# The second attention's turned outputs: a ScalarE copy and a GpSimd division in place of VectorE's normalisation

## The chip, the cores and the metric

The kernel runs on one core of a Trainium2 chip. The metric is the device time of one execution in microseconds (us). TensorE (PE) does the matmuls and the transposes, VectorE (DVE) reductions and elementwise work, ScalarE (ACT) exponentials and copies, GpSimd (POOL) small elementwise work from SBUF, and SyncE (SP) issues the DMAs. Matmul results land in PSUM, which has eight banks.

## The reference, cut to what matters

Four blocks with layer norms and residuals around them act on x of 2 x 1024 x 128: a causal attention with 16 heads of 8, a mixture of experts, a second attention without a mask, and a routed block on 64 chosen tokens per batch. The change concerns the second attention alone:

```
scores = jnp.einsum('bqhd,bkhd->bhqk', q, k)
attn = jax.nn.softmax(scores, axis=-1)
ctx = jnp.einsum('bhqk,bkhd->bqhd', attn, v)
return ctx.reshape(B, S, HIDDEN) @ Wo.T + bo
```

## The kernel before, in words

An attention (`attend`, L is 0 for the first and 1 for the second) works on `NG` = 8 groups n of four heads, one batch having four groups. For each group there are two passes over the scores.

The first pass finds the row maxima. It has 32 **jobs** per group. A job is two matmuls of PE (`first_job`, line L1358) that fill a pair of PSUM banks with 128 x 1024 scores, and one VectorE reduction (`row_max`, L1063) that reads the pair. There are two such pairs, banks 0-1 and 2-3. All things that go through them stand in one list, `Plan.line`, whose entries use the pairs in turn (`bank_of`). The entries are jobs, two transposed maxima per group (`max0`, `max1`; PE L1426, VectorE copy L1075) and two **turned outputs** per group (`out0`, `out1`). The semaphore `filled` counts what PE has written of the list, `taken` what VectorE has read. PE may write entry p when entry p-2, which had the same pair, is taken (`taken_before`).

The second pass has 16 **steps** s per group, eight for each half of the 1024 queries. In a step PE multiplies keys by queries twice (`scores`, L1383, two matmuls each), ScalarE takes four exponentials of 128 x 512 (L807), and PE multiplies them by the values, extended by a column of ones that gives the softmax's denominator (L1411). These scores use three other banks, the products with the values another one. After the last step of a half, ScalarE copies the product to the SBUF tile `OS` (`copy_out`, L796).

PE's queue is written out by hand. In a step it does: scores, a job, half of the values of the step before, scores, a job, the other half of the values. The jobs beside group n's steps 3 to 15 belong to group n+1. At the end of step 2 PE transposes `OS` of the group before into the pair that is next in the list (`out_rows`, L1435; this is `out1` of group n-1). At the end of step 9 it does so for `out0` of group n. VectorE then takes the turned output from PSUM (`normalise`, L1082 and L1084): a reciprocal of the 16 denominators of each row, and a multiplication of 128 x 128 that writes the tile `Y`. After a group's jobs 15 and 31 VectorE merges two tiles of maxima (L1069); GpSimd splits the result in three parts (`split_max`, L603 to L609), from which PE makes `max0` and `max1`.

In the last group there are no jobs from step 3 on. The first batch's part of `Y` is transposed at step 4 (`turn_y`, L1476), the second batch's after the attention, followed by the output projection (L1484), a layer norm (VectorE L960 and L963, GpSimd L549 to L558, ScalarE L743) and the routed block.

Of the kernel before, what the change touches and what calls it, by code (L numbers as in the profile page):

```python
# [22 lines left out]
ALU = mybir.AluOpType  # L23
# [9 lines left out]
G = 4  # L33
# [28 lines left out]
class Plan:  # L62
# [4 lines left out]
    def __init__(self, causal):  # L67
# [46 lines left out]
        self.all = len(line)  # L114

# [54 lines left out]
    def ends(self, what):  # L170

        return what in (("out0", NG - 1), ("out1", NG - 1), ("out1", NG - 2) if self.causal else ("max1", NG - 1))

# [139 lines left out]
def build(nc, a, out):  # L313
    ctx = ExitStack()
    with ctx:
# [68 lines left out]
        rden = sb("rden", [P, 2, 16])  # L384

# [154 lines left out]
        def _(pool):  # L540
# [26 lines left out]
            def post(name, more):  # L567
                for chunks in (range(2), range(2, CHUNKS)):
                    for half in range(1 + more):
                        for c in chunks:  # L570
                            inv_std(name, c, half)
# [13 lines left out]

            def split_max(L):
# [32 lines left out]
            constants = ((zeros[:, :], 0.0), (TK[:, :, :, :], 1.0), (Vx[:, :, :, :, :], 1.0),  # L619
# [91 lines left out]
            post("post2", True)  # L711
# [21 lines left out]
        def _(act):  # L733
# [56 lines left out]
            def attend(L, plan):  # L790
# [25 lines left out]
                copy_out(1, plan.n * NG)  # L816

# [137 lines left out]
        def _(dve):  # L955
# [98 lines left out]
            def attend(L, plan, beside_first, before_last, after_last):  # L1054
                taken, filled = sem(f"taken{L}"), sem(f"filled{L}")

                def row_max(n, jj):
# [7 lines left out]
                        .then_inc(taken, 1)  # L1065
# [6 lines left out]
                def copy_max(n, qh):  # L1072
# [3 lines left out]
                        .then_inc(taken, 1)  # L1076
# [19 lines left out]
                for n in range(NG):  # L1096
                    for s in range(plan.n):
# [12 lines left out]
                normalise(NG - 1, 1)  # L1110
# [200 lines left out]
        def _(pe):  # L1311
# [29 lines left out]
            def attend(L, plan, beside_first):  # L1341
# [3 lines left out]
                def first_job(n, jj):  # L1345
# [75 lines left out]
                def max_rows(n, qh):  # L1421

                    what = (f"max{qh}", n)
                    pe.wait_ge(taken, plan.taken_before(what))
                    pe.wait_ge(sem(f"max3_{L}"), 8 * n + 4 * qh + 4)
# [3 lines left out]
                def out_rows(n, qh):  # L1429

                    what = (f"out{qh}", n)
                    pe.wait_ge(taken, plan.taken_before(what))
                    pe.wait_ge(sem(f"out_copied{L}"), 2 * n + qh + 1)
# [56 lines left out]
            def beside_last(L, s):  # L1490
                if s == TURN_AT[L]:
                    pe.wait_ge(sem(f"taken{L}"), PLANS[L].place[("out1", NG - 2) if L == 0 else ("max1", NG - 1)])
                    turn_y(L, 0)
# [645 lines left out]
```

## Time and profile before

| What | Value |
|---|---|
| median of 3 runs | 883.0 us (879.91 to 884.33) |
| the profiled execution's own time | 882.73 us |
| its span, first to last instruction | 881.0 us |
| second attention, steady part | about 500 to 756 us of the span |
| end of the attention, before the output projection | about 797 to 802 us |
| granted clock of TensorE, mean | 0.919 of full |

Times within the profile are counted from the span's start. The execution's own time is 1.7 us longer than its span. The steady part repeats from half to half of a group's queries, every 19.6 us; one group is two halves.

### The profile page before, as it was taken

Reading aid. Unit: us, or ns where it says so; the run is one execution under the profiler, and the core shown is the slowest. Engines: PE = TensorE matmul, PEld = TensorE weight load, DVE = VectorE, ACT = ScalarE, POOL = GpSimd, SP = SyncE. Lnnn points to the kernel's source line nnn. Section 1 sums busy time; section 2 is a strip of 40 time slices with the busy share of each in tenths; the row PEclk is TensorE's granted clock in tenths of the full one; section 3 lists DMA queues with packets and bytes.
Section 4 is the critical chain, followed back from the end, with each engine's and each line's share of the span. In section 5 each row is a group of like instructions: output and inputs, shape, how many; then the busy total and the mean of one; then the engine's idle time right before and its main releaser. Section 6 shows DMA issues by size and latency. Waiting matters only on the chain.

```text
span 881.0 us, 17680 instructions
## 1 busy us (share of the span) xinstructions
PE 719.4 (82%) x7091; PEld 282.1 (32%) x7097; DVE 697.1 (79%) x1207; ACT 578.9 (66%) x1123; POOL 143.6 (16%) x298
## 2 busy tenths in 40 slices
PE   4764899999999986768767999999999999985464
PEld 4431443334333433433422222222222222323353
DVE  7568877977797557498679999999999999784556
ACT  1132577677767675667733899899999898894141
POOL 5223000000000115243133000000000000013403
PEclk9975899999999999798966999999999999998587
DMA  9392010111010000000443010101001000000001
GB/s 281 105 267 85 3 40 17 26 39 40 13 29 3 4 2 1 0 1 1 169 88 140 3 38 3 39 4 38 22 20 39 2 3 4 3 1 1 1 1 48
DMA packets 25550, 35.68 MB, mean 41 GB/s; under 512 B 5705, under 2 KB 12580, under 8 KB 25124
## 3 DMA queue, kind: packets, MB, share of 16 engines
q1 hardware_dynamic: 25468, 34.55, 14.3%
q8 instruction: 56, 0.92, 0.4%
q14 instruction: 26, 0.21, 0.1%
HBM read 20.52 MB, written 14.02 MB: 39 GB/s over the span
## 4 chain that ended last, share of the span: by engine, by line
PE 45%; DVE 32%; ACT 9%; POOL 6%; issue 4%; DMA 2%; SPq 1%; POOLq 0%; ACTq 0%; another core or an unknown queue 0%; DVEq 0%
PE ps L1411 15%; DVE nmax L1063 12%; DVE nmax_far L1063 10%; PE ps L1383 10%; PE ps L1358 6%; ACT probs L807 4%; PE ps L1328 2%; PE ps L1435 1%; POOL rstd L554 1%; ACT OS L796 1%; PE ps L1392 1%; DVE bn L960 1%; DMA OS<-masks_in 1%; PE ps L1484 1%; PE ps L1525 1%
## 5 line engine op out<-in xcount | busy, mean ns | idle before, releaser
L807 ACT ACTIVATE probs<-ps 128x512 f32<-128x512 f32 (+1 forms) x832 | 437.9, 579 | 129.7 <-PE ps L1383 66.9
L1063 DVE TENSOR_REDUCE nmax<-ps 128x2 f32<-128x1024 f32 (+3 forms) x256 | 283.3, 1118 | 33.8 <-PE ps L1364 22.0
L1411 PE MATMUL ps<-probs,Vx 128*9 128x256 f32 x3328 | 249.9, 376 | 8.9 <-ACT OS L796 7.6
L1063 DVE TENSOR_REDUCE nmax_far<-ps 128x2 f32<-128x1024 f32 (+2 forms) x192 | 207.9, 1083 | 8.0 <-PE ps L1358 6.8
L1358 PE MATMUL ps<-TK,TQ 48*128 48x512 bf16 (+3 forms) x896 | 168.0, 379 | 35.8 <-DVE nmax L1063 18.1
L1383 PE MATMUL ps<-TQ,TK 51*128 51x512 bf16 (+3 forms) x896 | 161.1, 368 | 7.8 <-ACT probs L807 3.8
L1383 PEld LDWEIGHTS ps<-TQ,TK 51*128 51x128 bf16 x896 | 41.3, 93 | 167.4 <-ACT probs L807 149.2
L1411 PEld LDWEIGHTS ps<-probs,Vx 128*9 128x9 f32 x3328 | 51.7, 89 | 126.5 <-issue 63.3
L603 POOL TENSOR_TENSOR nmax<-nmax,zeros 128x16 bf16<-128x16 f32 x32 | 7.0, 220 | 480.2 <-DVE nmax L1069 412.5
L1358 PEld LDWEIGHTS ps<-TK,TQ 48*128 48x128 bf16 x896 | 44.8, 96 | 83.1 <-DVE nmax L1063 42.2
L1364 PE MATMUL ps<-half_bf 64*128 64x128 bf16 x512 | 37.3, 230 | 0.0
L554 POOL TENSOR_TENSOR rstd<-veps,neg_half 128x4 f32<-128x4 f32 x32 | 33.4, 1043 | 1.6
L783 ACT ACTIVATE arena<-full 128x1024 bf16<-128x1024 f32 x8 | 8.5, 1057 | 37.9 <-DVE full L1051 37.8
L1328 PE MATMUL ps<-XNT,wqk 128*128 128x512 f32 x40 | 25.8, 797 | 9.3 <-ACT XNT L769 8.0
L1392 PE MATMUL ps<-half_bf 64*128 64x128 bf16 (+1 forms) x384 | 31.0, 239 | 0.0
L1364 PEld LDWEIGHTS ps<-half_bf 64*128 64x128 bf16 x512 | 25.8, 102 | 9.2 <-issue 2.1
L880 ACT ACTIVATE arena<-ps 88x512 bf16<-88x512 f32 x44 | 23.7, 595 | 6.9 <-PE ps L1622 6.8
L549 POOL TENSOR_SCALAR veps<-mv 128x4 f32<-128x4 f32 x32 | 9.3, 290 | 109.9 <-DVE mv L963 109.1
L1315 PE MATMUL ps<-ident,XN 128*128 128x128 f32 x48 | 9.9, 353 | 20.9 <-DMA OS<-masks_in 12.9
L743 ACT ACTIVATE TMP<-ps,shift,rstd 128x128 f32<-128x128 f32 x28 | 10.4, 458 | 23.6 <-POOL shift L558 23.6
L1219 DVE TENSOR_TENSOR arena<-XNT,ps 128x512 bf16<-128x512 f32 x22 | 14.8, 678 | 13.5 <-PE ps L1588 11.1
L970 DVE TENSOR_SCALAR XN<-X,mv,rstd 128x128 f32<-128x128 f32 x40 | 21.6, 813 | 3.0 <-POOL rstd L554 3.0
(226 smaller groups left out, 787.9 us busy)
## 6 DMA issues: line engine op xcount, KB each, us to landing
stack<-arena SPq DMA_DIRECT2D x8, 768.0 KB, 3.9
TQ<-stack SPq DMA_DIRECT2D x32, 192.0 KB, 3.6
TK<-stack SPq DMA_DIRECT2D x32, 192.0 KB, 4.4
stack<-arena SPq DMA_DIRECT2D x8, 512.0 KB, 4.0
stack<-arena SPq DMA_DIRECT2D x8, 256.0 KB, 2.6
arena<-down_in SPq DMA_DIRECT2D x1, 1536.0 KB, 6.5
X<-x_in SPq DMA_DIRECT2D x2, 512.0 KB, 5.3
TMP<-rope_in SPq DMA_DIRECT2D x1, 1024.0 KB, 9.4
```

Of the source, the lines that this page charges most:

```text
L554: pool.tensor_tensor(rstd[:, t], veps[:, t], neg_half[:, t], ALU.pow).then_inc(done, 1)
L807: act.activation(probs[:, s % 2, j, 0:width], ps[:, second_bank(L, n, s, j), 0:width], ACT.Exp, scale=SCALE).then_inc(exps, 1)
L880: ins = act.activation(hrelu[n % SLOTS][:, k, :], src[0:HH, :], ACT.Relu)
L970: dve.tensor_scalar(dst[:, i, :], src(c, t), mv[:, i, 0:1], rstd[:, i:i + 1], ALU.subtract, ALU.mult).then_inc(sem("normed_" + group(name, ...
L1063: dve.tensor_reduce((nmax, nmax_far)[half][:, par, qt // 4, :, col], ps[:, at:at + 2, 0:plan.keys(jj)], AX.X, ALU.max, negate=True)\
L1219: dve.tensor_tensor(xsT[u % SLOTS], XNT[:, CW * c:CW * c + CW], bank(SPREAD_BANK[u % 2]), ALU.mult)\
L1328: ins = pe.matmul(ps[:, at + 2 * r + c, :], wqk[L][:, side, r, :], XNT[:, T * b + CW * c:T * b + CW * c + CW], start=True, stop=True)
L1358: ins = pe.matmul(ps[:, at + e, 0:keys], TQ[rows, buf, pair, P * qt:P * qt + P], TK[rows, buf, pair, 512 * half:512 * half + keys], start= ...
L1364: ins = pe.matmul(ps[:, at + e, keys - P:keys], half_bf[rows, x, 0:P], half_bf[rows, x, P:2 * P], start=False, stop=(x == 1))
L1383: ins = pe.matmul(ps[:, second_bank(L, n, s, 2 * pair + e), off:off + 512 - c0], TK[rows, buf, pair, P * kt:P * kt + P], TQ[rows, buf, pai ...
L1392: ins = pe.matmul(ps[:, second_bank(L, n, s, 2 * pair + e), 0:P * blocks], half_bf[rows, x, 0:P], half_bf[rows, x, 2 * P:(2 + blocks) * P] ...
L1411: ins = pe.matmul(ps[32 * j:32 * j + VW, VALUE_BANK, q0:q1], Vx[:, n, kt, j, :], probs[:, s % 2, j, off:off + q1 - q0], start=(first and p ...
```

## The change

In the second attention alone (L = 1) VectorE no longer takes the turned outputs. ScalarE copies the 16 x 9 useful columns of a turned output from PSUM to a new tile `rows` (`copy_rows`). For `out1` of the group before, the copy stands in ScalarE's queue behind the second of the four exponentials of step 3. For `out0` it stands behind the second exponential of step 10. The last one stands at the end. GpSimd then does the division (`divide_rows`): the denominators to the power -1, with a tile `neg_one` of exponents, and the multiplication into `Y`. Its calls stand between the splits of the maxima, one output late, and the last three behind them.

The rule for the two bank pairs changes with it. An entry that VectorE takes now also counts the outputs behind it in the list as taken (`taken_by`), and PE waits with the entry two places behind an output until ScalarE has copied it (`outs_before`, `rows_copied`).

```
+    def taken_by(self, what):
+        after = self.place[what] + 1
+        while not self.causal and after < self.all and self.line[after][0][:3] == "out":
+            after += 1
+        return after - self.place[what]
+
+    def outs_before(self, what):
+        at = self.place[what] - (1 if self.ends(what) else 2)
+        if self.causal or at < 0 or self.line[at][0][:3] != "out":
+            return 0
+        return sum(w[0][:3] == "out" for w in self.line[:at + 1])
...
+            def divide_rows(n, qh):
+                pool.wait_ge(sem("rows_copied"), 2 * n + qh + 1)
+                pool.tensor_tensor(rden[:, qh, :], rows[:, qh, :, DH], neg_one[:, :], ALU.pow).then_inc(sem("rden1"), 1)
+                pool.wait_ge(sem("rden1"), 2 * n + qh + 1)
+                pool.tensor_tensor(Y[:, 4 * qh:4 * qh + 4, n, :].rearrange("p k (j d) -> p k j d", j=G),
+                                   rows[:, qh, :, 0:DH].rearrange("p (k j) d -> p k j d", j=G),
+                                   rden[:, qh, :].rearrange("p (k j) -> p k j", j=G).unsqueeze(3)
+                                   .to_broadcast([P, 4, G, DH]), ALU.mult).then_inc(sem("rows_divided"), 1)
...
+                        if L and n > 1 - qh:
+                            divide_rows(n - 2 + qh, 1 - qh)
...
+                def copy_rows(n, qh):
+                    what = (f"out{qh}", n)
+                    act.wait_ge(sem("filled1"), plan.place[what] + 1)
+                    if n:
+                        act.wait_ge(sem("rows_divided"), 2 * n + qh - 1)
+                    act.activation(rows[:, qh], bank(plan.bank_of(what)).rearrange("p (x v) -> p x v", v=32)[:, :, 0:VW],
+                                   ACT.Copy).then_inc(sem("rows_copied"), 1)
...
+                            if L and j == 1 and s == 3 and n:
+                                copy_rows(n - 1, 1)
+                            if L and j == 1 and s == plan.half + 2:
+                                copy_rows(n, 0)
...
+                if L:
+                    copy_rows(NG - 1, 1)
...
                             for what, m in plan.turned(n, s):
-                            (copy_max if what[:3] == "max" else normalise)(m, int(what[3]))
+                            if what[:3] == "max":
+                                copy_max(m, int(what[3]))
+                            elif L == 0:
+                                normalise(m, int(what[3]))
...
+                    if plan.outs_before(what):
+                        pe.wait_ge(sem("rows_copied"), plan.outs_before(what))
...
             pe.wait_ge(sem("taken1"), PLANS[1].all)
+            pe.wait_ge(sem("compared"), KT)
+            pe.wait_ge(sem("tied"), KT)
+            pe.wait_ge(sem("rows_divided"), 2 * NG)
             turn_y(1, 2)
```

PE's queue keeps its rows; only waits are added. Around the first `out1` (that of group 0, turned at the end of group 1's step 2) the rows of the changed kernel, with the semaphores that each waits for, are these. L1437 are scores, L1412 is a job, L1465 the values, L1493 the transposes of the output.

```order
L1493 MATMUL ps<-ident,OS 128x128 [waits out_copied1,taken1]
L1493 MATMUL ps<-ident,OS 128x128 x3
L1437 MATMUL ps<-TQ,TK 128x512 [waits exp1]
L1437 MATMUL ps<-TQ,TK 128x512
L1412 MATMUL ps<-TK,TQ 128x512 [waits taken1,loaded12]
L1412 MATMUL ps<-TK,TQ 128x512
L1465 MATMUL ps<-probs,Vx 9x256 [waits exp1]
L1465 MATMUL ps<-probs,Vx 9x256 x3
L1437 MATMUL ps<-TQ,TK 128x512 [waits exp1]
L1437 MATMUL ps<-TQ,TK 128x512
L1412 MATMUL ps<-TK,TQ 128x512 [waits rows_copied,taken1]
L1412 MATMUL ps<-TK,TQ 128x512
```

Only one thing is new there: the second job behind the transposes waits for `rows_copied`, which ScalarE sets, where before it waited for `taken1` alone.

ScalarE's queue of the changed kernel in the last two groups: L849 are exponentials, L829 the copies to `OS`, L837 the copies of turned outputs, L877 the copies behind `turn_y`.

```order
L849 ACTIVATE probs<-ps 128x512 x26
L829 ACTIVATE OS<-ps 128x512
L849 ACTIVATE probs<-ps 128x512 x10
L837 ACTIVATE rows<-ps 128x144
L849 ACTIVATE probs<-ps 128x512 x22
L829 ACTIVATE OS<-ps 128x512
L849 ACTIVATE probs<-ps 128x512 x6
L837 ACTIVATE rows<-ps 128x144
L849 ACTIVATE probs<-ps 128x512 x22
L829 ACTIVATE OS<-ps 128x512
L837 ACTIVATE rows<-ps 128x144
L877 ACTIVATE YT<-ps 128x512 x2
```

In the kernel before, the exponentials between two copies to `OS` stood in one unbroken piece of 32. Now each such piece is cut once by a copy of 128 x 144, and at the end a copy stands between the last `OS` and the copies to `YT`.

GpSimd's queue of the changed kernel at the end of the attention: L609 is the power, L611 the multiplication, L566 to L575 are the layer norm's small steps.

```order
L566 TENSOR_SCALAR veps<-mv 128x4 [waits norm_stats_a]
L571 TENSOR_TENSOR rstd<-veps,neg_half 128x4 [waits norm_rstd_a]
L566 TENSOR_SCALAR veps<-mv 128x4 [waits norm_stats_a]
L571 TENSOR_TENSOR rstd<-veps,neg_half 128x4 [waits norm_rstd_a]
L609 TENSOR_TENSOR rden<-rows,neg_one 128x16 [waits rows_copied]
L611 TENSOR_TENSOR Y<-rows,rden 128x4x32 [waits rden1]
L609 TENSOR_TENSOR rden<-rows,neg_one 128x16 [waits rows_copied]
L611 TENSOR_TENSOR Y<-rows,rden 128x4x32 [waits rden1]
L566 TENSOR_SCALAR veps<-mv 128x4 [waits norm_stats_a]
L568 TENSOR_SCALAR neg_mean<-mv 128x4
L571 TENSOR_TENSOR rstd<-veps,neg_half 128x4 [waits norm_rstd_a]
L575 TENSOR_TENSOR shift<-neg_mean,rstd 128x4 [waits norm_rstd_a,neg_mean_a]
```

Before, the layer norm's steps followed one another. Now the two divisions of the last group stand between those for the first batch (the first four rows) and those for the second batch.

## Rows read from the trace of the kernel before

**Rows 1.** The page's part 4: the chain that ended last, by line.

```profile
PE ps L1411 15%; DVE nmax L1063 12%; DVE nmax_far L1063 10%; PE ps L1383 10%; PE ps L1358 6%; ACT probs L807 4%; PE ps L1328 2%; PE ps L1435 1%; POOL rstd L554 1%; ACT OS L796 1%; PE ps L1392 1%; DVE bn L960 1%; DMA OS<-masks_in 1%; PE ps L1484 1%; PE ps L1525 1%
```

**Rows 2.** Busy time by stage: us, PE, PEld, DVE, ACT, POOL, PEclk, DMA, GB/s.

```profile
650.00:700.00 50.00, 47.66 (x510) 11.22 (x510) 48.88 (x51) 45.91 (x86) 1.75 (x8) 1.00 0.08 19
```

**Rows 3.** The chain in order of time, two turned outputs: start, us, what.

```profile
643.56 1.14 DVE nmax_far L1063
...
644.73 0.17 DVE nmax L1069
644.90 0.18 DVE rden L1082
...
645.10 0.29 DVE Y L1084
645.39 1.13 DVE nmax L1063
646.52 1.14 DVE nmax_far L1063
...
647.71 0.23 PE ps L1426
...
661.99 0.17 DVE rden L1082
...
662.48 1.23 DVE nmax L1063
663.70 1.14 DVE nmax_far L1063
...
667.37 0.23 PE ps L1426
```

**Rows 4.** Timeline of ScalarE and PE around both outputs: start, us, engine, instruction.

```profile
644.84 1.08 ACT L807 ACTIVATE probs<-ps 128x512 f32<-128x512 f32 x2 [0.59 <-PE ps L1383]
644.84 0.39 PE L1358 MATMUL ps<-TK,TQ 48*128 48x512 bf16 x2
...
645.94 0.38 PE L1358 MATMUL ps<-TK,TQ 48*128 48x512 bf16 x2
...
662.04 0.39 PE L1358 MATMUL ps<-TK,TQ 48*128 48x512 bf16 x2
...
662.21 5.49 ACT L807 ACTIVATE probs<-ps 128x512 f32<-128x512 f32 x10 [0.59 <-PE ps L1383]
...
663.14 0.38 PE L1358 MATMUL ps<-TK,TQ 48*128 48x512 bf16 x2
```

**Rows 5.** Groups of ScalarE by line and shape: count, busy us, mean ns.

```profile
L807 ACT ACTIVATE probs<-ps 128x512 f32<-128x512 f32 x768 | 416.9, 596 | 118.9 <-PE ps L1383 66.9 <-PE ps L1392 46.9
...
L893 ACT ACTIVATE Vx<-ps 128x128 f32<-128x128 f32 x8 | 1.4, 309 | 0.0
```

**Rows 6.** Groups of GpSimd by line and shape; L554 and L727 are powers.

```profile
L554 POOL TENSOR_TENSOR rstd<-veps,neg_half 128x4 f32<-128x4 f32 x32 | 33.4, 1043 | 1.6
...
L719 POOL TENSOR_SCALAR probs<-ident,nsel 128x128 f32<-128x128 f32 x16 | 9.6, 617 | 9.9 <-DVE YT L1835 9.9
...
L727 POOL TENSOR_TENSOR small<-small,neg_half 128x1 f32<-128x1 f32 x2 | 1.1, 568 | 0.2
```

**Rows 7.** The chain in order of time, end of the attention.

```profile
798.04 0.14 issue
798.18 0.64 PE ps L1435 x4
...
799.49 0.67 PE ps L1476 x4
...
800.18 0.61 ACT YT L829
...
802.41 0.89 DVE bn L960 x4
```

**Rows 8.** Timeline: PE's last work before its next pause.

```profile
805.39 1.04 PE L1987 MATMUL ps<-ident,YT 128*128 128x128 f32 x8
```

**Rows 9.** Busy time of that pause, columns as above.

```profile
810.00:810.50 0.50, 0.00 (x0) 0.00 (x0) 0.50 (x4) 0.00 (x0) 0.00 (x0) 0.74 0.00 0
```

More of the change, by code:

```diff
@@ L114, in __init__ @@
         self.all = len(line)
+        self.line = line
     def jobs_beside(self, n, i):
@@ L384, in build @@
         rden = sb("rden", [P, 2, 16])
+        rows = sb("rows", [P, 2, 16, VW])
+        neg_one = sb("neg_one", [P, 16])
         gateT = sb("gateT", [C, E])
@@ L565, in residual, with post @@
                     .then_inc(sem("x_added_" + group(name, c)), 1)
-            def post(name, more):
+            def post(name, more, beside=False):
                 for chunks in (range(2), range(2, CHUNKS)):
+                    if beside and 2 in chunks:
+                        divide_rows(NG - 1, 0)
+                        divide_rows(NG - 1, 1)
                     for half in range(1 + more):
@@ L618, in _ @@
             inv_std("ln0", 3, 1)
-            constants = ((zeros[:, :], 0.0), (TK[:, :, :, :], 1.0), (Vx[:, :, :, :, :], 1.0),
+            constants = ((zeros[:, :], 0.0), (neg_one[:, :], -1.0), (TK[:, :, :, :], 1.0), (Vx[:, :, :, :, :], 1.0),
                          (bias3[:, :], 0.0), (ones3[:, :], 1.0), (ones_bf[:, :], 1.0), (nmax3_cols[:, :, :, :], 0.0))
@@ L710, in _ @@
             split_max(1)
-            post("post2", True)
+            divide_rows(NG - 2, 1)
+            post("post2", True, True)
             for b in range(B):
@@ L1064, in row_max @@
                                       ps[:, at:at + 2, 0:plan.keys(jj)], AX.X, ALU.max, negate=True)\
-                        .then_inc(taken, 1)
+                        .then_inc(taken, plan.taken_by(what))
                     if plan.combined(qt // 4) and jj in (plan.early - 1, plan.n_jobs - 1):
@@ L1075, in copy_max @@
                     dve.tensor_copy(nmaxT[:, n % 2, qh, :], bank(plan.bank_of(what)).bitcast(BF16)[0:48, 0:P])\
-                        .then_inc(taken, 1)
+                        .then_inc(taken, plan.taken_by(what))
                 def normalise(n, qh):
@@ L1107, in attend @@
                         for what, m in plan.turned(n, s):
-                            (copy_max if what[:3] == "max" else normalise)(m, int(what[3]))
+                            if what[:3] == "max":
+                                copy_max(m, int(what[3]))
+                            elif L == 0:
+                                normalise(m, int(what[3]))
                 before_last()
-                normalise(NG - 1, 1)
+                if L == 0:
+                    normalise(NG - 1, 1)
                 after_last()
@@ L1424, in max_rows @@
                     pe.wait_ge(taken, plan.taken_before(what))
+                    if plan.outs_before(what):
+                        pe.wait_ge(sem("rows_copied"), plan.outs_before(what))
                     pe.wait_ge(sem(f"max3_{L}"), 8 * n + 4 * qh + 4)
@@ L1432, in out_rows @@
                     pe.wait_ge(taken, plan.taken_before(what))
+                    if plan.outs_before(what):
+                        pe.wait_ge(sem("rows_copied"), plan.outs_before(what))
                     pe.wait_ge(sem(f"out_copied{L}"), 2 * n + qh + 1)
@@ L1492, in beside_last @@
                     pe.wait_ge(sem(f"taken{L}"), PLANS[L].place[("out1", NG - 2) if L == 0 else ("max1", NG - 1)])
+                    if L:
+                        pe.wait_ge(sem("rows_copied"), 2 * NG - 2)
+                        pe.wait_ge(sem("rows_divided"), NG)
                     turn_y(L, 0)
@@ L1739 @@
 TURN_BANK = (None, None, 4, 5)
-POOL_CONSTS = 8
+POOL_CONSTS = 9
 BIAS_STEPS = 9
```

## The prediction

> **What bounds the kernel now.** I read first the chain that ended last [rows 1]. Five of its largest shares belong to the two attentions: PE's products with the values, VectorE's reductions of both kinds, and PE's two kinds of scores. No engine owns it. The view by stages says why [rows 2]: in 50 us of the steady second attention PE is busy 47.7, VectorE 48.9 and ScalarE 45.9, at a full granted clock. Three queues are nearly full, so the time is made where one waits for another.
>
> I therefore read the chain in order of time around the turned outputs [rows 3]. There the path lies on VectorE: reduction, reduction, (for `out1` the merge of 0.17), reciprocal, multiplication, reduction, reduction, and then PE with a transposed maximum. At `out1` that transpose starts at 647.71, when the second reduction behind the output has ended (646.52 + 1.14 = 647.66). At `out0` two more jobs follow; it starts at 667.37. The two transposes stand 19.66 us apart, which is one half. From each PE runs on as fast as it can, so a delay of VectorE in this stretch is a delay of the whole half. A delay before it must be looked for in PE's jobs and in ScalarE [rows 4].
>
> **What VectorE saves.** Reciprocal and multiplication hold VectorE from 644.90 to 645.39 at `out1` and from 661.99 to 662.48 at `out0`, 0.49 each [rows 3]. Such places with jobs behind them are thirteen: `out1` of groups 0 to 5 and `out0` of groups 0 to 6 (group 7 has no jobs from step 3 on). That would be 6.4 us. But two entries share a bank pair. While the output sits in one pair, the next job needs the other, which VectorE has read only when the reduction ahead of the output ends. At `out0` that is 661.99, and PE starts the job at 662.04 [rows 3, 4]. The job takes 0.39 on PE; with an estimated 0.04 for the signal VectorE can begin at 662.47. It begins at 662.48 today. The saving there is 0.01, because the normalisation filled a wait that exists anyway. At `out1` the job starts at 644.84, after PE's scores, and is ready at 645.27 instead of 645.39. But a reduction that begins after a pause takes 1.23 and one that follows another 1.13 [rows 3], so 0.12 shrinks to 0.02. I take the gain as nothing.
>
> **What the new wait costs.** The second job behind an output now waits for ScalarE's copy. ScalarE begins the pair of exponentials ahead of it at 644.84 and needs 1.08, so the copy is served from 645.92 [rows 4]. The trace has no copy of 128 x 144. Eight copies of 128 x 128 one behind the other take 1.4 us, 0.175 each, and 768 exponentials of 128 x 512 take 416.9, 0.543 each [rows 5]. Scaled by columns the first gives 0.20, the second 0.15; alone a 128 x 128 copy lasts 0.309, so 0.33 at most. I take 0.17. From ScalarE's end to PE's start the trace has 0.14 at the end of the attention [rows 7]; I take 0.08, and as bounds nothing and 0.14. So the job starts at 645.92 + 0.25 = 646.17; before it started at 645.94 [rows 4].
>
> What is late next is the reduction: 646.17 + 0.43 + 1.23 (VectorE has paused) ends at 647.83 instead of 647.66, which is 0.17 more for PE's transpose. At `out0` the pair begins at 662.21 and ends, by the same 1.08, at 663.29; the job starts at 663.54 instead of 663.14 [rows 4], and its reduction ends at 663.54 + 0.43 + 1.23 = 665.20 instead of 663.70 + 1.14 = 664.84 [rows 3]. That is 0.36, and the merge, the two jobs and the transpose behind it are late by as much. In sum 6 x 0.17 + 7 x 0.36 = 3.5 us. With the low ends (0.15 and nothing) the delays are 0.07 and 0.26, together 2.2; with the high ends (0.33 and 0.14) 0.39 and 0.58, together 6.4.
>
> The price of a copy behind another instruction has a page's figure too. The Trainium skill, "ScalarE: Activation LUTs", section "What ACT_TABLE_LOAD costs", puts an activation without pointer operands at 186 ns plus 0.833 ns per column, and lets one that follows another overlap by some 93 ns. By it 144 columns add 0.21 us and not 0.17, which would make the sum 13 x 0.04 = 0.5 us larger. The row of 596 ns for 512 columns [rows 5] lies close to the 613 that it gives; for the 128 columns in sequence the measured 0.175 is the lower, and I go by that.
>
> **What is hidden.** ScalarE's own time: 0.17 in a half of 19.6, where it idles 4.1 of 50 [rows 2]. If it had no room, 13 x 0.17 = 2.2 us would come on top. GpSimd is busy 1.75 of 50 [rows 2], and a division of some 3.6 us (below) ends long before the next split of maxima, one half later. In the last group nothing waits for VectorE's two missing normalisations, nor do ScalarE's two copies hold a job. The fill of `neg_one` at the start is less than any row of GpSimd shown [rows 6] and other constants are filled beside it: nothing. No DMA moves.
>
> **The end of the attention.** Here nothing hides anything. PE's last transposes end at 798.82, and VectorE's two instructions let PE go on at 799.49 [rows 7]. New: the copy alone, 0.33, to 799.15; a signal to GpSimd, about 0.1; the power on 128 x 16; another 0.1; the multiplication, for which I take the 0.62 of GpSimd's one pass over 128 x 128 [rows 6]. The power is the disputed price. On one column it takes 0.568 and on four 1.043 [rows 6], 0.158 per column more; by that line 16 columns take 0.568 + 15 x 0.158 = 2.94. Lower bound: as much as four columns, 1.04. Upper bound: four times that, 4.17. I take 2.94, the line through both rows. PE then goes on at 802.9, 3.4 later; by the bounds 1.5 and 4.6.
>
> PE would stand for 4.1 us there. After its work of 805.39 to 806.43 [rows 8] it stood too, and the granted clock fell from full to half within 810.0 to 810.5 [rows 9]. The new pause lasts a little longer than PE had then stood. If the clock falls, PE's part of the path from 799.49 to 802.41 (2.92 less the 0.61 of ScalarE's `YT` copy, 2.3 us [rows 7]) runs at 1.2 in place of 2.4 GHz, and takes up to twice as long. I take 2.0, with bounds 0 and 2.3.
>
> **Sum.** 3.5 + 3.4 + 2.0 = 8.9 us on the profiled execution's 882.7 gives 891.6. The median of the runs, 883.0, lies 0.3 above that execution, which is nothing beside the terms.
>
> **Rivals.**
> - *The clock holds.* The fall in the trace came late in a longer pause, and here it would have to come just before PE's work. Then 882.7 + 6.9 = 889.6.
> - *The power is cheap.* If a power on 16 columns costs little more than on four (1.04), the end costs 1.5, the pause is short and the clock holds: 882.7 + 3.5 + 1.5 = 887.7. For it: GpSimd's plain pass over 128 columns takes only 0.62 [rows 6]. Against it: its two power rows differ by 0.475 for three columns. The Trainium skill, "GPSIMD Engine Reference", section 4.1, has GpSimd about twice as slow as VectorE on two-input elementwise work; taken for the power as well, that would be 2 x 0.47 for both instructions, an end only some 0.9 us longer, and 887.1. The trace bears that out for plain operations, but its power on 128 x 4 alone lasts 1.04.
> - *The copy is not waited for.* If ScalarE's copy ended before PE reached the job, only the end would cost: 886.1, or 888.1 with the lower clock. Against it: at `out0` the pair of exponentials alone ends 0.15 after the job's old start.
> - *The other side: VectorE's time comes back.* If the next job could be filled while VectorE still reduces, the 0.49 would be saved at thirteen places: 882.7 - 6.4 + 3.4 = 879.7, or 881.7 with the lower clock. It decides as soon as the refill (0.48 from the reduction's end to the next one's start) gets shorter than the work removed; today both are equal to 0.01. Against it stand the two bank pairs, which the change leaves as they are.
> - *All prices at their high ends*: 6.4 + 4.6 + 2.3 = 13.3, so 896.0.
>
> **How the numbers follow.** The forecast has 0.37, the clock that holds 0.27, the cheap power 0.13, high prices 0.10, the copy not waited for 0.07, VectorE's time back 0.06. The predicted time is the forecast's, 891.6. The range goes from 885.5, below the copy that is not waited for, to 896.5, above the high ends; it leaves out the last case and what no row hints at. A measurement of this kernel tells about 0.5%, 4.4 us, from no change, so slower means above 887.4. That holds for the first two cases, high prices, most of the cheap power and a part of the copy not waited for: 0.84. Within 0.5% lie the rest of these and half of the last case: 0.13. Faster keeps 0.03.
>
> **What the new profile would show.** If the steps are right: VectorE has no reciprocal in the second attention, but stands for some 0.4 to 0.5 ahead of the first job behind an output and again for 0.1 to 0.4 ahead of the second. The second job's wait is put down to ScalarE's copy. The half lengthens from 19.6 by about 0.2 and 0.4 in turn. The last power on GpSimd lasts about 2.9 us and stands in the chain that ended last, and the granted clock is at half in some of the time from 802 to 810. I am wrong if the halves keep 19.6 or shorten (then the copy's place or the bank argument is wrong), if the power lasts near 1 us, or if ScalarE's exponentials get later throughout, which would mean that its copies do not fit between them.

## The result, and the profile after

The changed kernel takes 888.93 us (median of 4 runs, 888.69 to 889.28), the kernel before in the runs beside it 881.88 (4 runs, 879.91 to 884.33). The ratio is 1.0079, with a 95% interval of 1.0061 to 1.0097: the change costs 5.4 to 8.6 us. Forecast were 891.6 us and a cost of 8.9. Within the changed kernel's four executions the time hardly varies (0.6 us); before it varies by 4.4.

The profiled execution of the changed kernel took 889.05 us, its span is 887.3, its mean granted clock 0.919 as before. In the code after, L1111 are VectorE's reductions, L1123 its copies of transposed maxima, L1437 are scores, L1412 a job, L1465 the values, L1493 the transposes of an output, L1482 a transposed maximum, L849 the exponentials, L837 ScalarE's copy of a turned output, L609 and L611 GpSimd's power and multiplication, L1534 the transposes of `Y`, L1542 and L1545 the output projection.

The chain that ended last, by line, answers to [rows 1]:

```profile
PE ps L1465 16%; PE ps L1437 11%; DVE nmax L1111 10%; DVE nmax_far L1111 8%; PE ps L1412 7%; ACT probs L849 5%; PE ps L1493 2%; PE ps L1380 2%; ACT OS L829 1%; POOL rstd L571 1%; PE ps L1446 1%; DVE bn L1008 1%; PE ps L1542 1%; DMA OS<-masks_in 1%; PE ps L1586 1%
```

VectorE's two kinds of reductions have 18% of the span in place of 22, and PE's values, scores and jobs have 34 in place of 31: the path has moved from VectorE towards PE. The busy time of the stage that [rows 2] shows (columns as there):

```profile
650.00:700.00 50.00, 47.83 (x504) 11.34 (x504) 47.27 (x46) 45.58 (x87) 8.75 (x13) 1.00 0.09 19
```

VectorE has lost 1.6 us of its 48.9 in this stretch, and GpSimd has gained 7.0. PE and ScalarE are as full as before. Neither row says that the kernel is slower, or where; for that one has to go to the places.

The chain in order of time at one `out1` and the `out0` behind it (start, us, what) answers to [rows 3].

```profile
646.21 0.59 ACT probs L849
646.80 0.19 ACT rows L837
646.99 0.14 issue
647.12 0.41 PE ps L1412 x2
...
647.55 1.24 DVE nmax_far L1111
...
648.84 0.23 PE ps L1482
...
663.83 0.59 ACT probs L849
664.42 0.19 ACT rows L837
664.61 0.14 issue
664.75 0.41 PE ps L1412 x2
...
665.18 1.24 DVE nmax_far L1111
...
668.94 0.23 PE ps L1482
```

Before, the chain ran through VectorE alone from the reduction ahead of the output to the transposed maximum. Now it leaves VectorE: exponentials, ScalarE's copy, a wake-up of PE, the second job, and only then the reduction. The copy prolongs ScalarE's work by 0.19 (it ends at 646.99, the exponentials at 646.80), and PE starts 0.14 later.

The timeline of the same two places (a bracket is idle time before the row and what ended it) shows how far the two jobs are apart.

```profile
645.72 0.39 PE L1412 MATMUL ps<-TK,TQ 48*128 48x512 bf16 x2
646.14 1.23 DVE L1111 TENSOR_REDUCE nmax<-ps 128x2 f32<-128x1024 f32 x1 [0.37 <-PE ps L1412]
647.12 0.39 PE L1412 MATMUL ps<-TK,TQ 48*128 48x512 bf16 x2
647.55 1.23 DVE L1111 TENSOR_REDUCE nmax_far<-ps 128x2 f32<-128x1024 f32 x1 [0.18 <-PE ps L1412]
...
663.24 0.39 PE L1412 MATMUL ps<-TK,TQ 48*128 48x512 bf16 x2
663.67 1.23 DVE L1111 TENSOR_REDUCE nmax<-ps 128x2 f32<-128x1024 f32 x1 [0.49 <-PE ps L1412]
664.75 0.39 PE L1412 MATMUL ps<-TK,TQ 48*128 48x512 bf16 x2 [0.25 <-ACT rows L837]
665.18 1.23 DVE L1111 TENSOR_REDUCE nmax_far<-ps 128x2 f32<-128x1024 f32 x1 [0.28 <-PE ps L1412]
```

The jobs stand 1.40 and 1.51 us apart; in [rows 4] it was 1.10 at both. VectorE waits 0.37 and 0.49 ahead of the first reduction, which is where its reciprocal and multiplication stood, and 0.18 and 0.28 ahead of the second, which is new.

So it is at six places with an `out1` and six with an `out0`. The seventh `out0`, that of group 6, is another case:

```profile
742.14 1.23 DVE L1111 TENSOR_REDUCE nmax_far<-ps 128x2 f32<-128x1024 f32 x1 [0.52 <-PE ps L1412]
743.85 1.23 DVE L1111 TENSOR_REDUCE nmax<-ps 128x2 f32<-128x1024 f32 x1 [0.49 <-PE ps L1412]
744.99 1.23 DVE L1111 TENSOR_REDUCE nmax_far<-ps 128x2 f32<-128x1024 f32 x1
```

Here the second reduction behind the output follows the first without a wait. What is late is the reduction ahead of the output. Elsewhere a reduction that waits for its job begins 0.42 to 0.44 behind the job's start; here the job starts at 741.27 and the reduction 0.87 behind it, so it is 0.44 late. The copy, which stands behind it, does not cause that.

I measure the steady part from VectorE's second copy of transposed maxima in this attention to its fifteenth: thirteen halves. These are the two copies, before and after.

```profile
491.87 0.20 DVE L1075 COPY nmaxT<-ps 48x128 bf16<-48x128 bf16 x1
746.77 0.21 DVE L1075 COPY nmaxT<-ps 48x128 bf16<-48x128 bf16 x1
```

```profile
490.21 0.20 DVE L1123 COPY nmaxT<-ps 48x128 bf16<-48x128 bf16 x1
749.74 0.20 DVE L1123 COPY nmaxT<-ps 48x128 bf16<-48x128 bf16 x1
```

Before, the thirteen halves take 254.90 us (halves of 19.65 and 19.55 in turn), after 259.53 (20.10 and 19.80). That is 4.63 more, 0.45 in a half with an `out0` and 0.25 in one with an `out1`. The half of group 6's `out0` is 20.10 long as well, though VectorE's late start and not the copy makes it so.

The groups of instructions give the prices that the trace before did not have (count, busy us, mean ns, idle before).

```profile
L609 POOL TENSOR_TENSOR rden<-rows,neg_one 128x16 f32<-128x16 f32 x16 | 46.6, 2912 | 17.6 <-ACT rows L837 16.9
...
L611 POOL TENSOR_TENSOR Y<-rows,rden 128x128 f32<-128x128 f32 x16 | 6.5, 406 | 1.3
...
L837 ACT ACTIVATE rows<-ps 128x144 f32<-128x144 f32 x16 | 4.8, 298 | 0.8 <-PE ps L1493 0.8
...
L1132 DVE TENSOR_TENSOR Y<-ps,rden 128x128 f32<-128x128 f32 x16 | 4.7, 291 | 0.6
L1130 DVE RECIPROCAL rden<-ps 128x16 f32<-128x16 f32 x16 | 4.1, 257 | 10.0 <-PE ps L1493 10.0
```

The last two rows are the first attention's, which VectorE still normalises. GpSimd's multiplication (from SBUF) takes 1.4 times VectorE's (from PSUM), its power 11 times VectorE's reciprocal.

The end of the attention, as chain, answers to [rows 7]; below it stands the busy time of three stretches.

```profile
801.15 0.64 PE ps L1493 x4
...
801.81 0.30 ACT rows L837
...
802.18 2.91 POOL rden L609
...
805.16 0.42 POOL Y L611
...
805.71 1.94 PE ps L1534 x8
...
810.34 0.89 DVE bn L1008 x4
```

```profile
801.50:805.50 4.00, 0.27 (x3) 0.03 (x1) 0.00 (x0) 0.29 (x1) 3.24 (x2) 0.86 0.00 0
...
807.00:810.00 3.00, 3.00 (x16) 2.52 (x15) 0.00 (x0) 1.03 (x2) 0.00 (x0) 0.50 0.00 0
810.00:812.00 2.00, 2.00 (x15) 1.88 (x13) 1.17 (x8) 0.00 (x0) 0.32 (x2) 0.70 0.00 0
```

PE stands from 801.79 to 805.71, 3.92 us, where it stood 0.67. The granted clock falls within the pause (0.86 over the first of these stretches) and is at its half, 1.2 GHz, when PE works again; it stays there until after 810. From the first transpose of `Y` to the layer norm's first statistics it takes 4.61 us (805.71 to 810.32) and took 2.90. Pause and clock make 3.25 + 1.71 = 4.96 more: from the start of PE's last transposes of an output to those statistics it takes 9.19 us in place of 4.23.

So 4.63 + 4.96 = 9.59 us were lost at the two places, and the profiled executions differ by 889.05 - 882.73 = 6.32. The rest lies where no instruction was changed. The steady part begins 1.66 us earlier than before (490.21 and 491.87); the two traces differ by as much already at the program's first copy of transposed maxima, in the first attention (73.02 and 74.70), and over the nine profiles of this study that copy begins between 72.2 and 74.7. Another 1.81 is in the routed block: from its selection for the second batch (the row that follows `YT` on GpSimd) to its last layer norm's first statistics it took 37.13 us before and 35.32 after. The rows behind these statistics took 0.2 more. What this is worth the experiments say.

### The profile page after: what moved, and what is told of

It is laid out like the page before. It is cut to its first block, busy times and chain, and to the rows that moved or that the text cites. A ratio compares the mean times of both kernels' runs of the same rounds, so it can differ in the third digit from the quotient of the medians.

```text
span 887.3 us, 17742 instructions
## 1 busy us (share of the span) xinstructions
PE 722.1 (81%) x7091; PEld 285.7 (32%) x7097; DVE 692.0 (78%) x1175; ACT 581.4 (66%) x1139; POOL 196.2 (22%) x331
## 4 chain that ended last, share of the span: by engine, by line
PE 50%; DVE 26%; ACT 10%; POOL 6%; issue 5%; DMA 2%; SPq 1%; POOLq 0%; ACTq 0%; another core or an unknown queue 0%; DVEq 0%
PE ps L1465 16%; PE ps L1437 11%; DVE nmax L1111 10%; DVE nmax_far L1111 8%; PE ps L1412 7%; ACT probs L849 5%; PE ps L1493 2%; PE ps L1380 2%; ACT OS L829 1%; POOL rstd L571 1%; PE ps L1446 1%; DVE bn L1008 1%; PE ps L1542 1%; DMA OS<-masks_in 1%; PE ps L1586 1%
## 5 line engine op out<-in xcount | busy, mean ns | idle before, releaser
L849 ACT ACTIVATE probs<-ps 128x512 f32<-128x512 f32 (+1 forms) x832 | 438.0, 580 | 132.0 <-PE ps L1437 70.3
L1111 DVE TENSOR_REDUCE nmax<-ps 128x2 f32<-128x1024 f32 (+3 forms) x256 | 283.4, 1118 | 38.1 <-PE ps L1418 21.7
L1465 PE MATMUL ps<-probs,Vx 128*9 128x256 f32 x3328 | 249.4, 375 | 9.1 <-ACT OS L829 7.6
L1111 DVE TENSOR_REDUCE nmax_far<-ps 128x2 f32<-128x1024 f32 (+2 forms) x192 | 208.0, 1084 | 11.1 <-PE ps L1412 10.3
L1412 PE MATMUL ps<-TK,TQ 48*128 48x512 bf16 (+3 forms) x896 | 167.5, 377 | 38.4 <-DVE nmax L1111 18.0
L1437 PE MATMUL ps<-TQ,TK 51*128 51x512 bf16 (+3 forms) x896 | 161.0, 367 | 7.8 <-ACT probs L849 3.8
L1437 PEld LDWEIGHTS ps<-TQ,TK 51*128 51x128 bf16 x896 | 41.3, 93 | 167.3 <-ACT probs L849 148.5
L1465 PEld LDWEIGHTS ps<-probs,Vx 128*9 128x9 f32 x3328 | 51.6, 88 | 123.8 <-issue 63.1
L1412 PEld LDWEIGHTS ps<-TK,TQ 48*128 48x128 bf16 x896 | 45.2, 95 | 88.8 <-DVE nmax L1111 41.4
L609 POOL TENSOR_TENSOR rden<-rows,neg_one 128x16 f32<-128x16 f32 x16 | 46.6, 2912 | 17.6 <-ACT rows L837 16.9
L1380 PE MATMUL ps<-XNT,wqk 128*128 128x512 f32 x40 | 23.0, 722 | 9.5 <-ACT XNT L802 8.3
L1008 DVE BATCH_NORM_STATS2 bn<-ps 128x6 f32<-128x128 f32 x52 | 11.5, 282 | 22.3 <-PE ps L1545 14.8
L566 POOL TENSOR_SCALAR veps<-mv 128x4 f32<-128x4 f32 x32 | 8.7, 273 | 87.7 <-DVE mv L1011 86.9
L1367 PE MATMUL ps<-ident,XN 128*128 128x128 f32 x48 | 9.8, 354 | 21.1 <-DMA OS<-masks_in 13.1
```

The costliest lines, as they stand in the source:

```text
L609: pool.tensor_tensor(rden[:, qh, :], rows[:, qh, :, DH], neg_one[:, :], ALU.pow).then_inc(sem("rden1"), 1)
L849: act.activation(probs[:, s % 2, j, 0:width], ps[:, second_bank(L, n, s, j), 0:width], ACT.Exp, scale=SCALE).then_inc(exps, 1)
L1008: dve.bn_stats(bn[:, TC * c + t, :], src(c, t)).then_inc(st, 1)
L1111: dve.tensor_reduce((nmax, nmax_far)[half][:, par, qt // 4, :, col], ps[:, at:at + 2, 0:plan.keys(jj)], AX.X, ALU.max, negate=True)\
L1380: ins = pe.matmul(ps[:, at + 2 * r + c, :], wqk[L][:, side, r, :], XNT[:, T * b + CW * c:T * b + CW * c + CW], start=True, stop=True)
L1412: ins = pe.matmul(ps[:, at + e, 0:keys], TQ[rows, buf, pair, P * qt:P * qt + P], TK[rows, buf, pair, 512 * half:512 * half + keys], start= ...
```

## Experiments

The base is the changed kernel, except in the last experiment. Of longer edits the diff shows the core.

**The copy one step earlier.** ScalarE's copy stands behind the last exponential of the step in which PE turns the output, ahead of the two exponentials that the job had to wait for.

```diff
-                            if L and j == 1 and s == 3 and n:
+                            if L and j == 3 and s == 2 and n:
                                 copy_rows(n - 1, 1)
-                            if L and j == 1 and s == plan.half + 2:
+                            if L and j == 3 and s == plan.half + 1:
                                 copy_rows(n, 0)
```

> The copies of turned outputs stand one place earlier in ScalarE's queue, behind the last exponential of step 2 (step 9) and ahead of the pair of step 3 (step 10). Measure: thirteen halves, from the second to the fifteenth VectorE copy of transposed maxima, 254.90 us in the kernel before and 259.53 in the changed one. Theory (the job waits because the copy stands behind two exponentials): 254.6 to 255.4, and about 884.3 us in all. Rival A (VectorE's new pauses and its reductions that begin after a pause are the price, wherever the copy stands): 259 to 260, 888.9 us. Rival B (VectorE's freed 0.49 per output comes back once the copy is out of the way): 248 to 250, about 878 us.

Measured: 886.31 us, ratio to before 1.0048 (1.0028 to 1.0068), 2 us above the 884.3 expected. The thirteen halves take 255.59, just above the 254.6 to 255.4 expected, with halves of 19.72 and 19.52. The chain at an `out1`:

```profile
642.47 0.41 PE ps L1412 x2
...
642.90 1.23 DVE nmax L1111
644.13 1.14 DVE nmax_far L1111
...
645.32 0.23 PE ps L1482
```

ScalarE is no longer in it, and the second reduction follows the first without a wait. All of the steady loss is gone but 0.7 us. Of that, 0.45 is the half of group 6's `out0`, which is still 20.10: VectorE's late start there stays (0.52 of waiting ahead of the reduction, as in the changed kernel). So at twelve of the thirteen places the copy was the cause, through its place in ScalarE's queue; at the thirteenth it was not.

**The copy one pair of exponentials later.** The opposite direction: behind the fourth exponential, not the second.

```diff
-                            if L and j == 1 and s == 3 and n:
+                            if L and j == 3 and s == 3 and n:
                                 copy_rows(n - 1, 1)
-                            if L and j == 1 and s == plan.half + 2:
+                            if L and j == 3 and s == plan.half + 2:
                                 copy_rows(n, 0)
```

> The copy of a turned output stands two exponentials later in ScalarE's queue than in the changed kernel: behind the fourth exponential of its step and not behind the second. Nothing else differs. Theory (the second job behind an output waits for that copy, and with it the rest of the half): the copy is served one pair of exponentials later, 1.09 us by the changed kernel's rows, so each of the 13 places costs about 1.1 to 1.3 us more, and the 13 halves between the second and the fifteenth copy of the transposed maxima take 259.5 + 14 to 17 = 273 to 277 us; the time is near 904. Rival (the halves grew because ScalarE or PE has an instruction more to serve, wherever it stands): 13 halves stay at 259.5 and the time at 889. If the one step earlier gave back 0.3 to 0.4 per place, the step later should cost more than that, because behind the second exponential part of the wait still lay beside VectorE's reduction.

Measured: 915.09 us in a single execution (before 884.01). The thirteen halves take 284.25, beyond the 273 to 277 expected. Six of them take 21.1 or 21.3, which is 1.2 to 1.3 more than in the changed kernel, as the theory had it; thirteen of these would make 276. The other seven take 21.6 to 25.2. Half clock stands in six of these seven. The seventh, that of group 6's `out0`, has the full clock, and VectorE's late start makes it longer. The timeline at one of the places with half clock, the busy time just behind it, and that of the thirteenth half:

```profile
634.53 0.30 ACT L837 ACTIVATE rows<-ps 128x144 f32<-128x144 f32 x1
...
634.97 0.39 PE L1412 MATMUL ps<-TK,TQ 48*128 48x512 bf16 x2 [1.45 <-ACT rows L837]
...
636.38 1.04 PE L1465 MATMUL ps<-probs,Vx 128*9 128x256 f32 x8
```

```profile
636.00:640.00 4.00, 4.00 (x28) 0.52 (x24) 3.16 (x4) 2.25 (x5) 2.85 (x5) 0.57 0.00 0
752.08:773.75 21.67, 18.91 (x199) 4.56 (x197) 18.79 (x20) 17.94 (x34) 3.56 (x7) 1.00 0.01 3
```

PE now stands 1.45 us for the copy. Some 1.4 us later its values take 1.04 in place of 0.62, and the granted clock of 636 to 640 is 0.57. The pause is 1.45 us long at all thirteen places, and behind six of them the granted clock fell to half. So part of these pauses cost the clock as well; neither theory had that, and it carries the thirteen halves some 8 us beyond 276.

**Nobody takes the outputs.** No copy, no division and no wait for them; VectorE normalises the last output alone.

```diff
     def outs_before(self, what):
-        at = self.place[what] - (1 if self.ends(what) else 2)
-        if self.causal or at < 0 or self.line[at][0][:3] != "out":
-            return 0
-        return sum(w[0][:3] == "out" for w in self.line[:at + 1])
+        return 0
...
-                        if L and n > 1 - qh:
-                            divide_rows(n - 2 + qh, 1 - qh)
...
-                            if L and j == 1 and s == 3 and n:
-                                copy_rows(n - 1, 1)
-                            if L and j == 1 and s == plan.half + 2:
-                                copy_rows(n, 0)
```

> In the second attention nobody takes the turned outputs but the last one: no copy, no division, no wait for them on PE. It leaves out the normalised outputs of the second attention except the last, which VectorE normalises as in the kernel before; so this is the change with all of its cost taken away, and only VectorE's freed time is left. Theory (the removed 0.49 us of VectorE lay beside the refill of a bank pair, which waits for the reduction ahead of the output in any case): the 13 halves take 254 to 255 us, as in the kernel before (254.9), and the time is within 0.3% of it. Rival (VectorE's time does come back once nothing waits for a copy): 13 x 0.49 = 6.4 us less, 248.5 us and a time of about 876. In between, at out1 alone up to 0.12 per place: 254.1.

Measured: 884.63 us, ratio 1.001 (0.9986 to 1.0035). The thirteen halves take 255.58 (19.73 and 19.52, and one of 20.08 at group 6's `out0`, where VectorE starts late here too), 0.6 above the 254 to 255 expected and not 248.5. The timeline at an `out0`:

```profile
660.56 1.23 DVE L1098 TENSOR_REDUCE nmax_far<-ps 128x2 f32<-128x1024 f32 x1
...
661.84 0.39 PE L1409 MATMUL ps<-TK,TQ 48*128 48x512 bf16 x2
...
662.28 1.23 DVE L1098 TENSOR_REDUCE nmax<-ps 128x2 f32<-128x1024 f32 x1 [0.49 <-PE ps L1409]
```

Where VectorE normalised for 0.49, it now waits for 0.49: from the end of the reduction (661.79) PE refills the pair and VectorE reads it at 662.28. Removing VectorE's work here is worth nothing even when nothing replaces it. The halves are those of the early copy, to 0.02 each: a copy in that place costs nothing either.

**The last output by VectorE.** Only the output of the last group's second half goes back to VectorE, from PSUM; the steady part stays as changed.

```diff
-                if L:
-                    copy_rows(NG - 1, 1)
...
+                else:
+                    what = ("out1", NG - 1)
+                    dve.wait_ge(filled, plan.place[what] + 1)
...
+                    dve.reciprocal(rden_last[:, :], o[:, :, DH]).then_inc(sem("rden0"), 1)
...
-            pe.wait_ge(sem("rows_divided"), 2 * NG)
+            pe.wait_ge(sem("rows_divided"), 2 * NG - 1)
+            pe.wait_ge(sem("rden0"), 2 * NG + 2)
             turn_y(1, 2)
```

> The changed kernel, but the very last turned output is normalised by VectorE from PSUM, as in the kernel before. Measure: from PE's last transposes of the output to the first layer-norm statistics, 4.23 us in the kernel before and 9.19 in the changed one. Theory (copy, power and multiplication in sequence, then half clock): 4.2 to 4.4, granted clock 1.00 through the projection, thirteen halves unchanged at 259.5; 884.0 us in all. Rival (the clock falls there whatever the length of the pause): 5.9 to 6.2, 885.6 us. If what the changed kernel gains behind that place is a consequence of the low clock there, the total comes 1.5 us higher in either case.

Measured: 887.74 us, ratio 1.0059 (1.0036 to 1.0082). At its place it did what was expected: from the last transposes to the statistics 4.30 us, the steady part unchanged at 259.52. But the total missed: 884.0 was expected, 885.6 by the rival. Of the 4.9 us only 1.2 appear between the medians (1.8 between the ratios), and the intervals of the two ratios overlap. The routed block's stretch took 39.50 us in its profile, 4.2 more than in the changed kernel.

**PE kept busy in the pause.** Sixteen matmuls that nobody reads, while GpSimd divides.

```diff
             pe.wait_ge(sem("tied"), KT)
+            for _ in range(16):
+                pe.matmul(ps[:, 5, :], ident_bf[:, :], half_bf[:, 0, :], start=True, stop=True)
             pe.wait_ge(sem("rows_divided"), 2 * NG)
             turn_y(1, 2)
```

> The changed kernel, with 16 idle matmuls of 128 x 512 on PE (written to a free PSUM bank, read by nobody) between its last transposes of the output and its wait for GpSimd's division. The division is as long as before. Theory (1.7 us of the end's cost are the lower clock that follows the pause): granted clock 1.00 through the projection, 9.19 becomes 7.4 to 7.6, and 887.2 us in all. Rival (the clock there does not hang on what PE does in the pause, or the 1.7 have another cause): 9.1 to 9.3 and 888.9 us.

Measured: 889.07 us, ratio 1.0076 (1.0049 to 1.0102).

```profile
801.00:805.00 4.00, 3.87 (x20) 1.71 (x18) 0.00 (x0) 0.29 (x1) 3.10 (x2) 1.00 0.00 0
805.00:809.00 4.00, 3.49 (x30) 3.17 (x30) 0.81 (x5) 1.08 (x2) 0.21 (x1) 1.00 0.00 0
```

The clock stays at 2.4 GHz, and the stretch takes 7.40 us in place of 9.19. Of these 1.79 us, 1.70 are the clock: from the first transpose of `Y` to the statistics it takes 2.93 and took 4.63. The other 0.09 is the wake-up of PE behind GpSimd's multiplication, 0.04 here and 0.14 in the changed kernel. The total does not move, where 887.2 was expected (the rival's 888.9 fits it): the routed block took 36.67, 1.35 more than in the changed kernel.

**Both remedies.** The early copy, and the last output by VectorE (the two diffs together).

> Early copies and the last output by VectorE, both edits together. Theory (two independent costs and no gain from VectorE's freed time): thirteen halves at 254.6 to 255.4, the end at 4.2 to 4.4, and the time of the kernel before, 880 to 883 us. Rival A (VectorE's pauses are the price): 885 us. Rival B (VectorE's freed time comes back): 875 to 877 us, faster than before.

Measured: 882.36 us, ratio 1.0002 (0.9978 to 1.0026). The halves take 255.57, the end 4.30. With its two costs taken away the change shows neither gain nor loss, within 2 us either way.

**Only the pause, in the kernel before.** The steady part is untouched; PE waits at the end for a power that GpSimd raises and nobody reads.

```diff
+                    if beside and 2 in chunks:
+                        pool.wait_ge(sem("taken1"), PLANS[1].all)
+                        pool.tensor_tensor(pause[:, 0], pause[:, 0], pause[:, 1], ALU.pow).then_inc(sem("pause"), 1)
...
             pe.wait_ge(sem("taken1"), PLANS[1].all)
+            pe.wait_ge(sem("pause"), 2)
             turn_y(1, 2)
```

> The kernel before, untouched in its steady part, with one thing added at the end of the attention: when VectorE has taken the last output, GpSimd raises a tile of 128x16 to a power that nobody reads, and PE's transposes of Y wait for it. So PE's pause there grows from 0.67 us to about 3.8, as in the changed kernel, and all else is as before. From the end of PE's last transposes to the layer norm's first statistics it should take 4.23 + 3.1 + 1.7 (half the granted clock) = 9.0 us. Theory (the end costs some 5 us at its place, but the routed block behind it then runs at a higher granted clock and gives 1.5 to 2 us of it back: from the first row of the selection to the last statistics it took 37.1 before and 35.3 in the changed kernel): that stretch shortens to 35 to 36 us and the time is 3 to 3.5 us above the kernel before, ratio 1.0035 to 1.004. Rival (the shorter stretch is chance or comes from the steady part): the stretch stays at 37 and the time is 4.8 to 5 us above, ratio 1.0055.

Measured: 887.31 us, ratio 1.004 (1.0022 to 1.0058), which is 1.9 to 5.1 us. From the start of the last transposes to the statistics (that is what the expectation's 4.23 measures, though it says the end) it takes 8.51, 4.28 more than before:

```profile
799.39 2.90 POOL L572 TENSOR_TENSOR pause<-pause 128x16 f32<-128x16 f32 x1 [20.59 <-DVE Y L1090]
802.44 1.63 PE L1482 MATMUL ps<-ident,Y 128*128 128x128 f32 x8 [3.75 <-POOL pause L572]
...
806.57 0.89 DVE L966 BATCH_NORM_STATS2 bn<-ps 128x6 f32<-128x128 f32 x4 [7.25 <-PE ps L1493]
```

The pause makes 3.06 of that (3.73 in place of 0.67) and the clock 1.21, where 1.7 was expected. The routed block's stretch took 36.36, 0.8 less than before and not 1.5 to 2. The interval holds the theory's 3.3 us, the plain 4.3 and the rival's 4.8 alike, so this run does not decide between them.

The profiles together show where the totals part from the places. The same instructions of the routed block, by kernel, with the mean granted clock of the stretch:

| Kernel | Last transposes to statistics, us | Routed block, us | Its granted clock |
|---|---|---|---|
| before | 4.23 | 37.13 | 0.82 |
| changed | 9.19 | 35.32 | 0.84 |
| early copy | 9.19 | 35.33 | 0.84 |
| copy later | 8.70 | 36.69 | 0.78 |
| pause in the kernel before | 8.51 | 36.36 | 0.78 |
| PE kept busy | 7.40 | 36.67 | 0.78 |
| both remedies | 4.30 | 38.75 | 0.76 |
| last by VectorE | 4.30 | 39.50 | 0.72 |
| nobody takes | 4.30 | 39.58 | 0.72 |

The block's time moves by 4 us, and by and large it is longer where the granted clock is lower, though not in step (37.13 at 0.82, 36.36 at 0.78). Kernels with a long end have the short blocks. One profile each does not show that the one brings the other; the kernel before, with a short end, has 37.13. And executions of one and the same kernel differ by more than that: with both remedies ten of them took 879.0 to 889.1 us, the fastest at a mean granted clock of 0.923 and the slowest at 0.910; where nobody takes the outputs, 879.6 at 0.921 to 890.1 at 0.910. So a block's time in one profile may belong to that execution and not to the kernel.

## Why the prediction was right

The forecast was slower by 8.9 us, in three terms. Each was there, at its place, and the sum at the places was 9.6. The total, 7.05 between the medians, is no proof of that: the rival of a clock that holds, at +6.9 and 889.6, lies nearer to it than the forecast. It is the trace that decides for the three terms. The 891.6 lies 2.7 above the measured median because stretches that the sum left out gave time back, more than its terms were too small.

| Term | Forecast | Measured |
|---|---|---|
| second job behind an output | 3.5 | 4.63, of which 0.45 has another cause |
| pause at the end | 3.4 | 3.25 |
| granted clock behind the pause | 2.0 | 1.71 (1.70 by the busy PE) |
| VectorE's removed 13 x 0.49 | nothing | nothing |

- *The second job.* The mechanism is the one in the working: the copy is served behind two exponentials, and the first reduction of VectorE hides only a part of that. It is so at twelve places; the thirteenth, group 6's `out0`, lost its 0.45 to VectorE's late start. The size was low in one price. Copy and wake-up took 0.19 + 0.14 = 0.33, where I had taken 0.17 + 0.08 = 0.25. The 0.14 stood in [rows 7] as the upper bound, and I chose the middle; it was 0.14 at both places shown. The next point has a clue to which it will be. Adding 0.08 to the forecast's 0.17 and 0.36 gives 0.25 and 0.44, and the rows give 0.25 and 0.45. For the copy alone, 0.298 measured, the price of an activation in the Trainium skill, "ScalarE: Activation LUTs", section "What ACT_TABLE_LOAD costs", gives an estimate of 186 + 144 x 0.833 = 306 ns, and the trace agrees; behind another instruction it gives an estimate of 0.21 and the trace shows 0.19.
- *A clue to the wake-up.* PE starts 0.04 to 0.05 behind the engine it waits for where its instruction waits for one semaphore, and 0.14 where the semaphore that comes last is a further one in front of the same instruction, as `rows_copied` is behind `taken1`. VectorE's `Y` to the transposes of `Y` took 0.04 before, where `taken1` alone is waited for, and 0.14 with the longer list of waits in "The last output by VectorE"; with the idle matmuls between the waits, GpSimd's `Y` took 0.04 to reach the same transposes. No run varies the waits alone.
- *VectorE's time.* The argument by the two bank pairs held: the kernel in which nobody takes the outputs waits 0.49 at an `out0` where 0.49 of work stood, and its halves are within 0.1 of those before at twelve places. The rival that this time comes back is refuted, and so is that of a copy not waited for: at twelve places the second job starts 0.14 behind it, and the rows above show the chain running through it.
- *The end.* The line through the powers on one and four columns [rows 6] gave 2.94 for sixteen; it took 2.91. The multiplication took 0.41 and not 0.62: the nearest row in shape was an operation of another kind. The signals to and from GpSimd were 0.07, 0.07 and 0.14; the last, from GpSimd to PE, was not in the sum. That the term came out within 0.15 is in part luck: the multiplication was taken 0.21 too long, and this wake-up was left out. The rival of a cheap power is refuted, and with it the rule of a GpSimd that takes about twice VectorE's time on two-input elementwise work (the Trainium skill, "GPSIMD Engine Reference", section 4.1) as far as a power is concerned: 2.91 against a reciprocal of 0.257. For the multiplication, 0.41 against 0.29, the rule is on the high side; the prediction's sentence that the trace bears it out for plain operations does not hold for this one.
- *The clock.* It fell in the pause, and the path behind it became 1.71 longer. With PE kept busy through the same pause it did not fall, and 1.70 came back. The rival of a clock that holds is refuted for this pause.
- *What the sum left out* is that neither beginning nor routed block is the same from kernel to kernel. In the two profiles these give back 1.66 and 1.81 of the 9.6, and the medians differ by 7.05. The first is a difference that stands before any changed work. The second goes with the granted clock; whether the longer end brings it about, or the one execution profiled, stays open. The kernel before with only the pause was to settle that, and its interval is too wide.
- *Also open:* the wait at group 6's `out0`, where VectorE begins 0.4 late though its job is ready. It is in the changed kernel and in all six experiments built on it (0.49 to 0.52 of waiting), at any place of the copy and with none, and neither in the kernel before nor in that with only the pause, in which VectorE still normalises. What brings it about no run shows.

## What to carry to other kernels

Work taken from a full engine was worth nothing here, because it covered a wait that was there anyway: look for the refill or the wait that the work is covering, before counting its microseconds. What replaces it may stand one slot too late in another full queue; the same copy was free behind one pair of exponentials, cost 0.25 to 0.45 us a time behind the next, and 1.6 behind the one after. At the end of a phase, where nothing covers it, work is best left on the engine that does it fastest: here PE's longer pause cost its 3.25 us and, in the clock, 1.71 more.

## What the runs showed of the hardware

- GpSimd's power costs by the column: 0.568 us on 1, 1.04 on 4, 2.91 on 16 columns of 128 rows, while its multiplication of 128 x 128 takes 0.41.
- A pause of PE of 1.45 us in the steady part was followed by a granted clock at half at six of the thirteen places where it stood (halves up to 25.2) and not at the others (21.1 to 21.7); the pauses of 0.25 in the changed kernel never were.
- With sixteen matmuls without a reader, which kept PE busy for 3.6 of a wait of 3.8 us, the clock stayed at full. Without them it fell, and that cost 1.71 us behind a pause of 3.92 and 1.21 behind one of 3.73 (the pause in the kernel before).
- The same instructions of the routed block took 35.3 to 39.6 us, with a mean granted clock of 0.84 to 0.72, and executions of one kernel differed by 10 us. A change of some microseconds ahead of such a stretch cannot be read from totals alone.
